# The scan's sums and mask in a PSUM bank, and the state copy on VectorE, in a gated delta-rule layer

## The diff under test

The sums `nu` and a copy `kept` of the mask now lie in PSUM bank 1, which held the gate product of the second half before. The gate products of both halves share bank 6, so `gate_up` waits for the silu of the half before. `copy_state` on ScalarE is gone; a fifth step of `scan`, between sum and outer product, does it on VectorE. A new stream copies the mask into the bank once. All four order tables are written anew for these steps.

```diff
@@ -223,7 +223,7 @@
         kwq = [sb(f"kwq{s}", [P, TQ * U_AT * lane_tokens(s)]) for s in range(NSEG)]
         u = [sb(f"u{s}", [P, TQ * V2 * lane_tokens(s)]) for s in range(NSEG)]
         ws = two("ws", [P, MAX_M * TT // C, C, V2, SLOT])
-        nu, zero_state = sb("nu", [P, C, V2]), sb("zero_state", [P, GS])
+        zero_state = sb("zero_state", [P, GS])
         dn = two("dn", [P, GS, SLOT])
         states = two("states", [P, MAX_M * TT // C, GS, SLOT])
         qs = two("qs", [P, DK * V2 * max_lane])
@@ -246,8 +246,10 @@
         pre_banks = [banks[0:2] if s == 1 else banks[6:8] for s in range(NSEG)]
         ps_h, ps_r, ps_z, ps_yT = (bank[:, 0:MAX_M * P] for bank in banks[2:6])
         ps_oT, ps_xq = banks[5][:, MAX_M * P:], banks[2][:, MAX_M * P:MAX_M * P * 3 // 2].bitcast(BF16)
-        ps_gate, ps_up = (banks[6], banks[1]), banks[7]
+        ps_gate, ps_up, ps_scan = banks[6], banks[7], banks[1]
         lane_banks = banks[2:6]
+        nu = ps_scan[:, 0:C * V2].rearrange("p (i v) -> p i v", v=V2)
+        kept = ps_scan[:, 4 * C * V2:4 * C * V2 + GS * SLOT]
 
         def ps_coef(s):
             return banks[0][:, 0:PAIRS * lane_chunks(s)]
@@ -265,6 +267,7 @@
         csum_ok, coef_ok, first_kq_ok, first_kq_in, first_wu_ok = (sem(n) for n in ("csum_ok", "coef_ok", "first_kq_ok",
                                                                                     "first_kq_in", "first_wu_ok"))
         u_ok, scan_ok, copy_ok, osel_ok = (sem(n) for n in ("u_ok", "scan_ok", "copy_ok", "osel_ok"))
+        keep_ok = sem("keep_ok")
         oT_ok, wo_ok, ssh_ok, rsh_ok, h_ok = (sem(n) for n in ("oT_ok", "wo_ok", "ssh_ok", "rsh_ok", "h_ok"))
         y_ok, ytr_ok, yT_ok, gu_ok, silu_ok, act_ok = (sem(n) for n in ("y_ok", "ytr_ok", "yT_ok", "gu_ok", "silu_ok",
                                                                         "act_ok"))
@@ -582,9 +585,9 @@
                 if s == 0 and half == 0:
                     pe.wait_ge(qkvb_ok, 4 * NSEG)
                     pe.wait_ge(w2_ok, 9)
-                elif s > 0:
-                    pe.wait_ge(silu_ok, 2 * (s - 1) + half + 1)
-                for bank, weights in ((ps_gate[half], wg), (ps_up, wu)):
+                else:
+                    pe.wait_ge(silu_ok, 2 * s + half)
+                for bank, weights in ((ps_gate, wg), (ps_up, wu)):
                     if weights is wu and 2 * s + half > 0:
                         pe.wait_ge(act_ok, 2 * s + half)
                     for i in range(FC // 2):
@@ -794,12 +797,6 @@
                                .rearrange("p (v t) -> p t v", v=V2), ACT.Copy).then_inc(u_ok, 1)
                     yield
 
-            def copy_state(n):
-                s, at = place_of(n)
-                sc.wait_ge(scan_ok, scanned(n))
-                activation(dn[n % 2][:, :, 0], state_before(s, at), ACT.Copy).then_inc(copy_ok, 1)
-                yield
-
             def copy_oT(s):
                 sc.wait_ge(osel_ok, s + 1)
                 if s >= 1:
@@ -839,7 +836,7 @@
                 if s >= 1:
                     sc.wait_ge(act_ok, 2 * (s - 1) + half + 1)
                 w = slice(0, FC // 2 * SEG_TILES[s] * P)
-                activation(gate[:, half, w], ps_gate[half][:, w], ACT.Silu).then_inc(silu_ok, 1)
+                activation(gate[:, half, w], ps_gate[:, w], ACT.Silu).then_inc(silu_ok, 1)
                 yield
 
             def first_norm(s):
@@ -878,7 +875,6 @@
             sc.wait_ge(zero_ok, 1)
             activation(table_warm[:], zero_state[:, 0:1], ACT.Silu)
             streams = [("kq", 0, first_kq()), ("u", 0, first_wu())]
-            streams += [("copy", n, copy_state(n)) for n in range(SCAN_CHUNKS)]
             for s in range(NSEG):
                 streams.append(("sqx", s, square_x(s)))
                 streams.append(("xn", s, normed_x(s)))
@@ -1063,6 +1059,12 @@
                 tt(rsb[i][:, 0:n], rs[i][:, n:2 * n], raw_of(s)[:, 0, 3, :], ALU.mult).then_inc(norm_ok, 1)
                 yield
 
+            def keep_beside_sums():
+                dve.wait_ge(consts_in, 16)
+                dve.wait_ge(qkvb_ok, 8)
+                V.tensor_copy(kept, keep).then_inc(keep_ok, 1)
+                yield
+
             def scan(n):
 
                 s, at = place_of(n)
@@ -1070,6 +1072,8 @@
                 tq, t = at // lane_chunks(s), at % lane_chunks(s) * C
                 t = slice(t, t + C)
                 base = scanned(n)
+                if n == 0:
+                    dve.wait_ge(keep_ok, 1)
                 if at % lane_chunks(s) == 0:
                     if s == 0:
                         dve.wait_ge(first_kq_in, tq + 1)
@@ -1088,12 +1092,14 @@
                 if at % lane_chunks(s) == 0:
                     dve.wait_ge(u_ok, TQ * s + tq + 1)
                 dve.wait_ge(scan_ok, base + 1)
-                V.tensor_reduce(nu[:], w, AX_X, ALU.add).then_inc(scan_ok, 1)
+                V.tensor_reduce(nu, w, AX_X, ALU.add).then_inc(scan_ok, 1)
                 yield
                 d = dn[n % 2]
+                V.tensor_copy(d[:, :, 0], previous).then_inc(copy_ok, 1)
+                yield
                 dve.wait_ge(scan_ok, base + 2)
                 tt(d[:].rearrange("p (v k) i -> p v k i", v=V2)[:, :, :, 1:],
-                   nu[:].rearrange("p i v -> p v i").unsqueeze(2).broadcast_to(shape),
+                   nu.rearrange("p i v -> p v i").unsqueeze(2).broadcast_to(shape),
                    rows_kb.unsqueeze(1).broadcast_to(shape), ALU.mult).then_inc(scan_ok, 1)
                 yield
                 if s >= 2 and at % lane_chunks(s) == 0:
@@ -1102,7 +1108,7 @@
                             dve.wait_ge(osum_ok[s - 2], q + 1)
                 dve.wait_ge(copy_ok, n + 1)
                 dve.wait_ge(scan_ok, base + 3)
-                V.tensor_tensor_scan(states[s % 2][:, at].rearrange("p g i -> p (g i)"), keep,
+                V.tensor_tensor_scan(states[s % 2][:, at].rearrange("p g i -> p (g i)"), kept,
                                      d[:].rearrange("p g i -> p (g i)"), 0.0, ALU.mult, ALU.add).then_inc(scan_ok, 1)
                 yield
 
@@ -1230,6 +1236,7 @@
             streams.append(("rows", 0, key_and_query_rows(dve, tt, 0)))
             streams.append(("pairs", 0, pair_products(dve, tt, 0)))
             streams.append(("solve", 0, solve(dve, tt, did, after, 0)))
+            streams.append(("keep", 0, keep_beside_sums()))
             streams += [("scan", n, scan(n)) for n in range(SCAN_CHUNKS)]
             for s in range(NSEG):
                 streams.append(("qk", s, norm_qk(s)))
```

In the tables `copy.0` to `copy.63` leave ScalarE's, and each `scan.n` has five steps instead of four. From VectorE's, before and after:

```diff
-    "read.7 scan.22*3 scan.23*2 qk.5 scan.23*2 scan.24*4 scan.25 qk.5 scan.25*3 act.0 scan.26*4 scan.27*4 scan.28*4 "
...
+    "scan.22 read.5 scan.22*4 scan.23 read.5 scan.23*4 scan.24*5 scan.25 read.6 scan.25*4 scan.26 read.6 scan.26*3 "
```

## The program it belongs to

```python
def delta_rule(q, k, v, beta):            # H=16 heads, dk=dv=8
    def step(Sm, inp):
        qi, ki, vi, bi = inp
        Sk = jnp.einsum('bhkv,bhk->bhv', Sm, ki)
        upd = ki[..., :, None] * (vi - Sk)[..., None, :]
        Sm = Sm + bi[..., None, None] * upd
        return (Sm, jnp.einsum('bhkv,bhk->bhv', Sm, qi))
    _, out = jax.lax.scan(step, S0, (qt, kt, vt, bt))
...
x = rmsnorm(hidden, ln1)                  # hidden (16, 512, 128)
q, k = l2norm(silu(x @ Wq)), l2norm(silu(x @ Wk))
v, beta = silu(x @ Wv), sigmoid(x @ Wb)
h = hidden + delta_rule(q, k, v, beta) @ Wo
y = rmsnorm(h, ln2)
h = h + (silu(y @ Wg) * (y @ Wu)) @ Wd
x = layernorm(hidden + h)
out = layernorm(x + fp8(x) @ W8.T + bias)
```

## Baseline

| | |
|---|---|
| time, median of 3 runs | 228.81 us (228.0 to 229.5) |
| profiled execution | 230.35 us, its span 228.8 us |
| VectorE busy | 163.2 us (71%), 531 instructions |
| TensorE busy | 146.2 us (64%), 708 instructions |
| GpSimd busy | 103.4 us (45%), 201 instructions |
| ScalarE busy | 65.6 us (29%), 252 instructions |
| chain that ended last | PE 40%, DVE 28%, issue 16%, ACT 5%, POOL 4% |

### Its profile

How to read it: one execution, slowest core, us unless ns; L and a number is a source line. 1 busy time by engine, 2 the same in 40 slices (tenths; PEclk the granted TensorE clock), 3 DMA queues, 4 the chain that set the end, 5 groups by cost and what they waited for, 6 DMA issues and landing times.

```text
span 228.8 us, 3943 instructions; the slowest of 8 cores (223.4 to 228.8 us)
## 1 busy us (share of the span) xinstructions
PE 146.2 (64%) x708; PEld 130.3 (57%) x708; DVE 163.2 (71%) x531; ACT 65.6 (29%) x252; POOL 103.4 (45%) x201
## 2 busy tenths in 40 slices
PE   0366888925002998404999495983585899876820
PEld 0244668924002998304999494972385798764720
DVE  1142857558998788788888888888888884875653
ACT  4375361051110211221111134242234324244310
POOL 0041065395886002788435478577447543501100
PEclk9999998555555555555555557589589555997965
DMA  5932332014219210003800000600033000000000
GB/s 109 283 117 46 82 79 56 17 32 91 77 15 202 64 23 0 0 1 61 208 17 17 3 0 0 142 3 6 3 48 111 0 7 11 3 0 27 24 11 13
DMA packets 14185, 11.49 MB, mean 50 GB/s; under 512 B 7536, under 2 KB 12656, under 8 KB 14160
## 3 DMA queue, kind: packets, MB, share of 16 engines
q1 hardware_dynamic: 10080, 9.78, 18.3%
q10 hardware_dynamic: 3888, 1.26, 2.3%
q0 software_dynamic: 192, 0.20, 0.3%
HBM read 2.64 MB, written 0.52 MB: 14 GB/s over the span
## 4 chain that ended last, share of the span: by engine, by line
PE 40%; DVE 28%; issue 16%; ACT 5%; POOL 4%; DMA 2%; ACTq 2%; DVEq 2%; SPq 1%; POOLq 0%
PE bank L549 14%; PE bank L592 6%; DVE ws L1084 6%; DVE states L1105 6%; PE bank L507 5%; DVE dn L1095 5%; PE bank L495 5%; DVE nu L1091 3%; DMA xa<-x 2%; PE bank L533 2%; PE bank L557 2%; PE bank L617 2%; PE bank L480 1%; POOL pprod L389 1%; ACTq L782 1%
## 5 line engine op out<-in xcount | busy, mean ns | idle before, releaser
L549 PE MATMUL bank<-osum,cs 128*128 128x64 f32 (+1 forms) x232 | 47.7, 393 | 28.5 <-DVE osum L424 28.4
L549 PEld LDWEIGHTS bank<-osum,cs 128*128 128x128 f32 x232 | 47.3, 308 | 30.3 <-issue 29.9
L1105 DVE TENSOR_TENSOR_SCAN states<-cs,dn 128x144 f32<-128x144 f32 x64 | 37.1, 580 | 13.1 <-ACT dn L800 6.2
L800 ACT ACTIVATE dn<-states 128x16 f32<-128x16 f32 x63 | 14.6, 231 | 78.9 <-DVE states L1105 76.7
L1084 DVE TENSOR_TENSOR ws<-kwq,states 128x128 f32<-128x128 f32 x63 | 27.2, 431 | 4.4 <-ACT ws L773 0.8
L424 POOL TENSOR_TENSOR qs<-states,kwq 128x256 f32<-128x256 f32 (+1 forms) x30 | 17.9, 612 | 25.4 <-DVE states L1105 25.4
L1095 DVE TENSOR_TENSOR dn<-nu,kwq 128x128 f32<-128x128 f32 x64 | 24.7, 385 | 4.2
L407 POOL TENSOR_TENSOR solve_tmp<-pair,rows 128x192 f32<-128x192 f32 (+10 forms) x35 | 19.6, 560 | 13.2 <-ACT pair L754 9.2
L1091 DVE TENSOR_REDUCE nu<-ws 128x16 f32<-128x144 f32 x64 | 19.2, 300 | 5.2 <-DVE ws L1084 0.5
L411 POOL TENSOR_TENSOR rows<-rows,solve_tmp 128x192 f32<-128x192 f32 (+10 forms) x35 | 19.7, 562 | 4.3 <-POOL solve_tmp L407 0.4
L507 PE MATMUL bank<-pprod,w1s 128*128 128x56 f32 (+1 forms) x96 | 18.7, 371 | 4.5 <-POOL pprod L389 4.5
(11 more groups left out here) (136 smaller groups left out, 243.0 us busy)
## 6 DMA issues: line engine op xcount, KB each, us to landing
kwq<-rows SPq DMA_DIRECT2D x8, 384.0 KB, 6.4
kwq<-rows SPq DMA_DIRECT2D x12, 192.0 KB, 3.8
raw<-qkvb SPq DMA_DIRECT2D x16, 64.0 KB, 2.5
w2s<-pack SPq DMA_DIRECT2D x1, 961.5 KB, 9.0
cs<-consts SPq DMA_DIRECT2D x1, 841.5 KB, 6.9
raw<-qkvb SPq DMA_DIRECT2D x26, 32.0 KB, 2.1
w1s<-pack ACTq DMA_DIRECT2D x1, 264.5 KB, 3.4
xa<-x SPq DMA_DIRECT2D x4, 64.0 KB, 4.2
```

The costliest lines, as they stand in the source:

```text
L549: last = mm(dst, select[:, b, v, :], osum_of(s)[:, k, v].rearrange("p (m t) -> p m t", t=TT), start=(v == 0 and k == 0), stop=(v == V2 - 1 ...
L1105: V.tensor_tensor_scan(states[s % 2][:, at].rearrange("p g i -> p (g i)"), keep, d[:].rearrange("p g i -> p (g i)"), 0.0, ALU.mult, ALU.ad ...
```

## A guess before measuring

VectorE's chain of 64 dependent chunks was taken as the bound; 13.8 + 6.2 - 6 - 1 = 13 us shorter, less 2 us for TensorE at half clock, so 11 us reach the end: 218 us, between 211 and 225.

## Measured

The edit saved 5.2% of the run time.

The changed kernel takes 216.44 us (median of 3 runs, 216.24 to 217.69) against 228.81 us: ratio 0.9476, 95% interval 0.9402 to 0.9551, 12.4 us less. A second comparison gave 216.67 against 229.78 us, ratio 0.9421 (0.9325 to 0.9517).

A forecast was written before the change was run, and what follows sets the result against it.

The forecast's parts named there:

- PSUM frees both instructions: VectorE's scan and outer product: with one operand in PSUM, undisturbed by GpSimd, (0.120 + 0.095) x 64 = 13.8 us less.
- An operand in PSUM costs no more: VectorE's scan and outer product: expected at their undisturbed 460 and 290 ns with one operand in PSUM.
- 11 of these 13.8 us reach the end after 1 us for bank and mask and 2 us for stretches that TensorE sets: VectorE's chunk chain shortens 13.8 + 6.2 - 6 - 1 = 13 us; less 2 us for half-clock TensorE, 11 us arrive.
- The copy's wait (6.2 us) goes, its instructions cost 6 us: VectorE's 6.2 us wait for ScalarE's copy goes; 63 partly hidden copies cost 0.05 to 0.15 us each, likely 6 us.
- the forecast's counter-case: GpSimd wait moves to `ws` and copy, PSUM operands cost 0.1 us each; chain grows 2 us, 231 us; slower chance 0.06.
- The 27 us behind the last chunk stay: After VectorE's last of 64 chunks: the 27 us that follow stay unchanged.

## Afterwards

### Why the prediction was right, and where its terms were off

The forecast was 218 us, between 211 and 225, and 216.4 us was measured. The main cause of the gain is the one it named: before the change, VectorE's scan and outer product read two operands from SBUF and waited for whatever GpSimd tensor_tensor was running; with one operand in PSUM they don't. With the PSUM operands alone, in the old order and with the copy on ScalarE, the kernel took 221.7 us against 230.3 us on the same chip, 8.6 us less, and scan and outer product fell from 580 and 385 ns to 456 and 289 ns. That GpSimd is the one waited for was shown by the reverse: with all operands in SBUF and most of GpSimd's work left out (its pair products and solve cut to an eighth or less, its read-outs to a half or a quarter), the two took 465 and 316 ns and the kernel 211.7 us. With the new order and the copy on VectorE, but sums and mask back in SBUF, the kernel took 225.1 us, 7 to 8 us more than the changed one.

- **PSUM frees both instructions** (13.8 us less busy, forecast from the quiet and the mean durations): right, 14.1 to 14.3 us were measured. The Trainium skill ("SBUF — State Buffer", Who interferes with whom) has the same rule: a VectorE instruction with two SBUF inputs contends with a GpSimd instruction that reads SBUF, one with at most one SBUF input does not, outside the 2-port modes. By that rule, the trace agrees: the longest of 64 scans went from 1164 to 458 ns.
- **An operand in PSUM costs no more** was assumed. Right for the two that read it: the median scan took 456 ns with the mask in PSUM and 458 without, the median outer product 291 and 292. The sum that writes PSUM has a median of 310 ns, was 302, which makes 0.5 us in 64 chunks. The Trainium skill ("VectorE: DVE Perf Modes", The TRN2 errata — SBUF-src ops pay a fixed extra latency per instruction) has for VectorE a fixed part of 120 cycles from PSUM against 58 from SBUF; at the 0.96 GHz of the same table that is an estimated 65 ns more for each. The measured pairs don't show it, and they decide.
- **11 of these 13.8 us reach the end after 1 us for bank and mask and 2 us for stretches that TensorE sets**: too much. With the PSUM operands alone (old order, copy on ScalarE, shared bank) 8.6 us arrived. The chain met its other partners earlier: the wait for ScalarE's copy grew from 6.2 to 8.7 us, and the product `ws`, still all in SBUF, collided more (28.6 us, was 27.2). VectorE's wait for TensorE's gate and up products was 1.7 us with the PSUM operands alone (2.3 before), no sign of 2 us more. What the shared gate bank alone costs was not tried.
- **The copy's wait (6.2 us) goes, its instructions cost 6 us**: right as a sum. The move alone measured 0.8 us less, with an interval that holds zero. Both reasons were only half right. Of the 6.2 us, 3.3 were one wait at 43.5 to 46.8 us in which ScalarE itself stood 7.0 us before a product of TensorE, the copy behind it in its order. With the copy on VectorE and the old order this part came back as a wait for ScalarE's squares (5.8 to 9.0 us in all). And a quiet copy is free, where 0.05 to 0.15 us each had been forecast: between the sum's start and the outer product's start lie 126.38 - 125.97 = 0.41 us with the copy and 117.14 - 116.74 = 0.40 without (fences below). What the copy costs is collisions with GpSimd, as the forecast's counter-case had it, by which the waiting moves to `ws` and to the copy: in the changed kernel its median is 173 ns, but its mean 250 and its longest 754, an estimated 63 x 0.077 = 4.9 us in all.
- **The new order tables** had no term in the sum: that is the step that failed. With both other parts and the old tables the kernel took ratio 0.960 of before; with the new ones 0.948 and 0.942, some 3 to 4 us. With the operands in SBUF the new tables and the shared bank together gave 4.5 us. The old order let VectorE stand 4.3 us at about 44 us for squares that ScalarE made late, and, with the copy on VectorE, 2.5 us at about 183 us for a product of TensorE; how the gain divides between the two is open. The 3 to 4 us that the sum left out and the 2 us that it gave the PSUM operands too much nearly cancel, so the hit within 1.6 us is partly luck.
- **The 27 us behind the last chunk stay**: right, 27.5 us against 27.8.

Quiet chunks on VectorE, before (timeline, from 116.7 us):

```profile
116.74 0.30 DVE L1091 TENSOR_REDUCE nu<-ws 128x16 f32<-128x144 f32 x1
117.14 0.29 DVE L1095 TENSOR_TENSOR dn<-nu,kwq 128x128 f32<-128x128 f32 x1
```

and after (from 125.9 us), the copy in the gap:

```profile
125.97 0.31 DVE L1095 TENSOR_REDUCE bank<-ws 128x16 f32<-128x144 f32 x1
126.19 0.17 DVE L1098 COPY dn<-states 128x16 f32<-128x16 f32 x1
126.38 0.29 DVE L1101 TENSOR_TENSOR dn<-bank,kwq 128x128 f32<-128x128 f32 x1
```

A copy that meets GpSimd, in the changed kernel (timeline, from 131.9 us):

```profile
131.90 0.45 POOL L410 TENSOR_TENSOR solve_tmp<-pair,rows 128x128 f32<-128x128 f32 x1
131.97 0.42 DVE L1098 COPY dn<-states 128x16 f32<-128x16 f32 x1
```

### What to carry to other kernels

When one VectorE instruction on the critical chain has a mean well above its shortest (580 against 444 ns for the scan here), lay its long ones beside GpSimd's timeline. If they coincide, move one operand to PSUM; here that cost the reading instructions nothing that shows. Work out what the other instructions of the chain then wait for: 14 us less busy gave 8.6 us here. Before counting a wait for a small step of another engine as saved, look at what that engine itself was waiting for just before: 3.3 of the 6.2 us for the copy were TensorE's. A change that also carries a new order needs a term for the order, from the longest waits in which an engine stands while its main chain is ready.

### What the runs showed of the hardware

A VectorE copy of 16 f32 elements per partition, one input and SBUF to SBUF, also waits for GpSimd: median 173 ns, longest 754 ns in the changed kernel. The Trainium skill ("SBUF — State Buffer", Who interferes with whom) counts a copy among the operations that can, in the 2-port modes, take the ports that VectorE shares with GpSimd; by that rule, the trace agrees. The sum (`nu`), whose only input is in SBUF, did not lengthen beside GpSimd: its longest is 305 ns in the kernel before, and its mean lies between 299 and 309 ns in all kernels. A small VectorE instruction between two dependent ones, itself independent of the first, fits into the gap that is there anyway (0.41 us from start to start with and 0.40 without it).
